# One run a query: attention rows with heads innermost, transposes by DMA, and a reordered last stage

## What was changed

- Rows in memory are now keys x heads, heads innermost. A query's diagonal is then one run of 784 (local) or 752 (class) elements, for the gather and for the scatter; softmax writes P with its zeros into such a run.
- The images of P are rows of 112 x 16 at a pitch of 1808, zero-filled later, in 16 pieces paced by the matmul chunks.
- P is loaded by query, sorted by head (GpSimd for classes, ScalarE for tiles) and transposed by DMA. The transposes of the two layernorm outputs go to the DMA also.
- Tokens of a tile are reordered (by 4), on the host and in the access patterns.
- Softmax is in two halves, and ScalarE's exponential lies between them.
- In STEPS_C the feed-forward layer comes a tile later, in alternating PSUM banks; gating and the last addition are GpSimd's, and six tiles of x are held, not four.

```diff
+ROW = WK * H
+SK = ROW + H
+IMG = TOK * SK
...
 def steps_b():
...
+    for w in range(NU + 1):
+        if w < NU:
+            yield "sort", w, 0
+        if w + 2 < NU:
+            yield "raw", w + 2, 0
...
+        if w:
+            yield "cpv", w - 1, 0
...
 def steps_c():
+    for s in range(NQ + 5):
+        if 0 <= s - 4 < NQ:
+            yield "fin1", s - 4
         if s < NQ:
             yield "pv", s
+        if 0 <= s - 4 < NQ:
+            yield "fin2", s - 4
+        if s + 2 < NQ:
+            yield "sort", s + 2
         if 0 <= s - 1 < NQ:
             yield "op", s - 1
+        if 0 <= s - 3 < NQ:
+            yield "ffn", s - 3
         if 0 <= s - 1 < NQ:
             yield "ln", s - 1
...
+    def sort(e, w, n):
...
+        if n < NU:
+            e.tensor_copy(sv(rk, SRT[n % 2], [128, 16], [1, WK]), sv(rk, RAW[n % 2], [1, 16], [16, WK])).then_inc(S["sp"], 1)
+        else:
+            e.copy(sv(rk, SRT[n % 2], [128, 16], [1, WK]), sv(rk, RAW[n % 2], [1, 16], [16, WK])).then_inc(S["so"], 1)
...
         def scatter(v):
...
+            e.dma_start(out=bass.AP(t["pcimg"], 2 * v * 64 * SK, [[SK, 128], [1, 752]]),
+                        in_=sv(rw1, CP[v % 2], [1, 752])).then_inc(sem, 16)
             for k in range(2):
+                e.dma_start(out=bass.AP(t["plimg"], (2 * v + k) * SK, [[32 * SK, 64], [1, 784]]),
+                            in_=sv(rw1, LP[v % 2], [1, 784], p0=k * 64, np_=64)).then_inc(sem, 16)
...
-            for s0, n, p0, step in CGROUPS:
-                e.dma_start(out=bass.AP(t["pcimg"], v * UNIT + p0 * IMG, [[IMGSKEW, 128], [step * IMG, n], [1, 16]]),
-                            in_=P_[:, s0 * 16:(s0 + n) * 16].rearrange("p (s h) -> p s h", h=16)).then_inc(sem, 16)
...
+        def turn(n):
...
+            e.dma_start_transpose(out=sv(h_, o_, [128, 16], [1, 128]), in_=sv(rk, SRT[n % 2], [1, 2048])
+                                  ).then_inc(S[f"tp{n % 2}"], 16)
...
             if kind == "ln2":
...
+                e.dma_start_transpose(out=sv(ry, (g % 4) * 4096 + (a % 4) * 128, [512, 8], [1, 128]),
+                                      in_=yt(a)).then_inc(S[f"yt{a % 2}"], 16)
...
+            if kind == "pv":
...
+                e.tensor_tensor(GA[tt % 2].rearrange("p (a n) -> p a n", a=8),
+                                AT[tt % 2].rearrange("p (a n) -> p a n", a=8),
+                                sv(ry, GSLOT[g] * 4096 + (tt % 4) * 128, [512, 8], [1, 128]),
+                                ALU.mult).then_inc(S["ga"], 1)
+            elif kind == "fin2":
...
+                e.tensor_tensor(X, X, FO[tt % 2], ALU.add).then_inc(S["fin"], 1)
```

More of the change, by code:

```diff
@@ L79, in steps_a @@
[L79 to L84, removed]
+        work = [("k", g, i) for i in range(8)]
+        if 1 <= g < 4:
+            work += [("v", 4 * (g - 1) + i // 2, i % 2) for i in range(8)]
+        if g >= 3:
+            work += [("q", g, i) for i in range(8)]
+        qk = [("loc", qt, c8) for qt in range((g - 4) * 4, (g - 3) * 4) for c8 in range(2)] if g >= 4 else []
+        per = len(work) // 4
+        for i, st in enumerate(work):
+            if g + 1 < NG:
+                if i % per == 0:
+                    yield "ln1", 4 * (g + 1) + i // per, 0
+                elif i % per == per // 2:
+                    yield "ln2", 4 * (g + 1) + i // per, 0
+            yield st
+            if i % 2 == 1 and qk:
+                yield qk.pop(0)
@@ L85 @@
+SOFT = {}
 for _v in range(NU):
-    SMAX.setdefault(int(2.5 + 1.25 * _v), []).append(_v)
+    SOFT.setdefault(int(5 + 1.15 * _v), []).append(_v)
 def steps_b():
[L91 to L104, removed]
-            yield "gather", v, 0
-        for v in SMAX.get(s, ()):
-            yield "soft", v, 0
-        if s == 24:
+    v2 = -1
+    for s in range(16):
+        if s < 4:
+            yield "loc", 12 + s, 0
+        yield "v", 12 + s, 0
+        if s < 4:
+            yield "loc", 12 + s, 1
+        yield "cqk", s, 0
+        yield "cqk", s, 1
+        yield "v", 12 + s, 1
+        yield "cqs", s, 0
+        for v in SOFT.get(s + 1, ()):
+            yield "gather", v, 0
+        for v in SOFT.get(s, ()):
+            yield "soft1", v, 0
+            if v:
+                yield "soft2", v - 1, 0
+    for w in range(2):
+        yield "raw", w, 0
+    for w in range(3):
+        yield "vc", w, 0
+    gates = [("g", g, i) for g in range(3, 7) for i in range(8)]
+    yield gates.pop(0)
+    yield gates.pop(0)
+    for w in range(NU + 1):
[3 more added lines that the diff above has]
+            yield "raw", w + 2, 0
+        for _ in range(2 if w < 13 else 1):
+            if gates:
+                yield gates.pop(0)
+        if w:
+            yield "cpv", w - 1, 0
+            if w + 2 < NU:
+                yield "vc", w + 2, 0
+        s = 16 + w
+        for v in SOFT.get(s + 1, ()):
+            yield "gather", v, 0
+        for v in SOFT.get(s, ()):
+            yield "soft1", v, 0
+            yield "soft2", v - 1, 0
+            if v == NU - 1:
+                yield "soft2", v, 0
+        if w == 10:
@@ L139 @@
     if _st[0] in ("loc", "cqk"):
-        ROWS[_st] = len(ROWS) // 2
+        ROWS.setdefault(_st[:2], len(ROWS))
 NCHUNK = len(CHUNK)
-ROW_AT = {n: (k, a, 1) for (k, a, c8), n in ROWS.items()}
+ROW_AT = {n: st for st, n in ROWS.items()}
 def on_dve(st):
-    return st[0] == "cpv" or (st[0] == "loc" and (st[1] < 12 or st[2] == 0))
+    return st[0] in ("cpv", "loc")
 FREED = []
 for _st in PAIR:
-    _d = on_dve(_st)
-    FREED.append(("prv" if _d else "pra", 1 + sum(x[0] == ("prv" if _d else "pra") for x in FREED)))
+    _s = "prv" if on_dve(_st) else "pra"
+    FREED.append((_s, sum(x[0] == _s for x in FREED) + 1))
 NQS = 6
 GSLOT = {3: 4, 4: 3, 5: 0, 6: 1}
-NB_ = 6
+NFILL = 16
+NX = 6
 def build_program():
@@ L170, in build_program @@
     din("xs", [TOT, D])
-    for w in ("wk", "wq", "wg"):
-        din(w, [4, 128, 2048])
+    for wname in ("wk", "wq", "wg"):
+        din(wname, [4, 128, 2048])
     din("wv", [2, 128, 4096])
     din("wo", [128, 8192])
[L175 to L180, removed]
+    din("consts", [128, 40])
+    din("brow", [1, 2 * D])
+    din("se2", [128, NS])
+    din("pbm", [NU, 128, NS * H], F16)
+    din("g1", [2, 4, 128, 128])
+    din("g2", [2, 128, 64])
     t["out"] = nc.dram_tensor("out", [TOK, D], F32, kind="ExternalOutput")
     dint("vimg", [TOT * D])
[L183 to L186, removed]
+    dint("simg", [IMG])
+    dint("cimg", [IMG])
+    dint("plimg", [IMG])
+    dint("pcimg", [IMG])
     dint("wbimg", [128 * 8192])
@@ L292, in blk_done @@
[L292 to L300, removed]
+    signal("pj", "qk", "pvl", "op", "ffn")
+    signal("sq", "yn", "pjev", "pra", "ex", "so", "sq1", "sq2", "x2", "sq3", "fo")
@@ new lines, in build_program, with rows_done @@
+    signal("eps", "cst", "bn", "ag", "rstd", "nmr", "prv", "lg", "s1", "mx", "sub", "zs", "rz", "pd",
+           "bias", "mg", "bn1", "ag1", "r1", "x1", "bn2", "ag2", "r2", "m2", "bn3", "ag3", "r3", "m3", "m4")
+    signal("zt", "lpz", "un", "gt", "sp", "ga", "fin")
+    signal("cl", "se", "xa0", "xa1", "xa2", "xa3", "yt0", "yt1", "wk0", "wk1", "wk2", "wk3", "wv0", "wv1",
[3 rows of a table added]
+    for i in range(NX):
+        signal(f"xs{i}", f"o{i}")
+    rows_sem = ("s0", "s1r")
+    UNFOLD_SLOTS = 12
+    def rows_done(n):
+        return S[rows_sem[n % 2]], 32 * (n // 2 + 1)
@@ L316, in pair_banks, with fm_chunk @@
             return 4 + 2 * (m % 2)
-        def fm_chunk(st, weights, sl, oc, g):
+        def fm_chunk(st, weights, g, oc):
             dst = chunk_banks(st)
-            w.wait_ge(S["yev"], 4 * g + 4)
+            for i in range(2):
+                w.wait_ge(S[f"yt{i}"], 16 * (2 * g + 2))
             for ic in range(8):
@@ L518, in act_program @@
                         w.wait_ge(S["gt"], gn - 1)
+                    else:
+                        for i in range(2):
+                            w.wait_ge(*rows_done(2 * NU - 2 + i))
                     e.activation(TH[gn % 2], src, AF.Tanh, bias=gbc[:, b_:b_ + 1], scale=0.5).then_inc(S["pjev"], 1)
                     gn += 1
-            elif kind in ("loc", "cqk") and not on_dve(st):
-                rows(st, b_)
+            elif kind == "cqk":
+                m, n = PAIR[st], ROWS[st[:2]]
+                b = 4 + 2 * (m % 2)
+                w.wait_ge(S["qk"], m + 1)
+                o = row_buffer(st)
+                e.copy(sv(rs, o + 8 * b_, [1, 2], [2, 4], [16, WK]),
+                       sv(ps, b * 512, [512, 2], [WK, 4], [1, WK])).then_inc(S["pra"], 1)
+                if b_:
+                    w.wait_ge(S["pra"], FREED[m][1])
+                    for k in range(2):
+                        e.dma_start(out=bass.AP(t["cimg"], (2 * a + k) * 64 * SK, [[ROW, 64], [1, ROW]]),
+                                    in_=rs[k * 64:(k + 1) * 64, o:o + ROW]).then_inc(S[rows_sem[n % 2]], 16)
             elif kind == "cqs":
-                m, s = PAIR[st], a % NQS
```

(166 more changed lines are left out.)

567 lines of the change are left out of this document (234 added, 333 removed), and 3 rows, old and new, of the table S.

## The computation

```python
x1 = x + layernorm(attn(layernorm(x)))
x2 = x1 + layernorm(ffn(layernorm(x1)))
# attn: q, k, v = h @ qkv_w.T + qkv_b, split in heads
logit[i] = (q . k[n - o_i]) / 8 * (1 + q . scale_embed[i]) + pos_bias[i]   # -inf where n < o_i
p = softmax(logit over the 44 offsets)
out = sum_i p[i] * v[n - o_i] * if_gain[head]
return (out * sigmoid(h @ gate_w.T + gate_b)) @ out_w.T + out_b
# ffn: a 1024 x 1024 matrix unfolded from small tensors, plus a bias
```

## Where the time went without the edit

| What | Reading |
|---|---|
| time, two runs | 907.08 and 908.36 us, median 907.72 |
| profiled execution | 912.85 us; slowest core's span 911.2 us |
| first K chunks in the chain of waits | 45.24 us |
| waits there behind a V store | 13.22 us at 65.65, 14.24 us at 104.47 |
| last chunks of STEPS_A in the chain | 278.10 us |
| last store of scattered P in the chain | 613.73 us |
| class P times V in the chain | 639.28 to about 669 us |
| first output projection in the chain | 674.45 us |
| busy share | PE 70%, VectorE 44%, ScalarE 30%, GpSimd 20% |
| DMA moved | 128.49 MB; HBM read 85.39 MB, written 52.69 MB |

### One profiled run, no edit

One profiled execution on the slowest core, in us unless ns is written; L12 is line 12 of the kernel. 1 busy time (PEld: TensorE's weight loads), 2 busy tenths in 40 slices (PEclk: granted clock), 3 DMA queues, 4 the chain that ended last, 5 costly groups with the idle time before them and its releaser, 6 DMA issues.

```text
span 911.2 us, 13824 instructions; the slowest of 8 cores (901.1 to 911.2 us)
## 1 busy us (share of the span) xinstructions
PE 634.3 (70%) x4896; PEld 326.7 (36%) x4896; DVE 405.1 (44%) x741; ACT 274.9 (30%) x399; POOL 180.2 (20%) x239
## 2 busy tenths in 40 slices
PE   0196969999994776636653083565978877878873
PEld 0143434444442443313321041333544433434431
DVE  1331323355521141552540335275247777777773
ACT  0243334545531433322331011021112223223232
POOL 8000018888201000000000332455310000000000
PEclk9998979999997789767767585778898999999986
DMA  7999984344225677887768988966491543534211
GB/s 129 202 266 335 324 260 140 103 115 146 73 62 102 191 82 119 100 115 110 79 101 188 164 165 96 134 90 177 120 271 30 170 139 122 174 122 139 93 47 46
DMA packets 197438, 128.49 MB, mean 141 GB/s; under 512 B 164952, under 2 KB 165080, under 8 KB 194812
## 3 DMA queue, kind: packets, MB, share of 16 engines
q1 hardware_dynamic: 184460, 77.37, 38.8%
q0 software_dynamic: 11904, 50.14, 22.8%
q10 hardware_dynamic: 1008, 0.11, 0.1%
HBM read 85.39 MB, written 52.69 MB: 152 GB/s over the span
## 4 chain that ended last, share of the span: by engine, by line
PE 28%; DVE 23%; DMA 18%; SPq 16%; issue 8%; ACT 6%; DVEq 1%; ACTq 0%
PE ps L323 19%; DMA rw<-cimg 7%; SPq L870 6%; DMA vimg<-rv 4%; DVE stt L573 4%; DVE stt L574 3%; DVE rw L682 3%; DMA rx<-xs 3%; SPq L873 3%; SPq L857 2%; PE ps L430 2%; PE ps L333 2%; DVE rq L713 2%; ACT rx L545 2%; SPq L868 2%
## 5 line engine op out<-in xcount | busy, mean ns | idle before, releaser
L323 PE MATMUL ps<-ry,rw 128*128 128x512 f16 x960 | 232.3, 398 | 34.7 <-ACT rx L519 33.8
L323 PEld LDWEIGHTS ps<-ry,rw 128*128 128x128 f16 x960 | 93.6, 102 | 151.4 <-issue 59.1
L333 PE MATMUL ps<-rw,ry 128*128 128x512 f16 x448 | 119.8, 422 | 0.0
L387 PE MATMUL ps<-rk 112*64 112x64 f16 x1024 | 66.2, 297 | 50.6 <-DMA rk<-vimg 37.6
L387 PEld LDWEIGHTS ps<-rk 112*64 112x64 f16 x1024 | 56.9, 129 | 64.5 <-issue 64.5
L430 PE MATMUL ps<-rw 128*128 128x512 f16 x256 | 72.6, 434 | 0.0
L534 ACT ACTIVATE rx<-rx 128x704 f32<-128x704 f32 x16 | 12.6, 790 | 181.9 <-DVE rx L603 181.9
L653 DVE COPY ry<-ps 128x1024 f16<-128x1024 f16 x28 | 19.4, 692 | 104.3 <-PE ps L401 104.3
L333 PEld LDWEIGHTS ps<-rw,ry 128*128 128x128 f16 x448 | 44.3, 105 | 58.9 <-issue 21.4
L430 PE MATMUL ps<-rq,rw 128*128 128x512 f16 x256 | 63.7, 394 | 0.0
L372 PE MATMUL ps<-seb,rq 64*64 64x44 f16 x512 | 18.3, 277 | 62.1 <-ACT rs L483 62.1
(11 more groups left out here) (89 smaller groups left out, 811.3 us busy)
## 6 DMA issues: line engine op xcount, KB each, us to landing
rx<-xs SPq DMA_DIRECT2D x28, 512.0 KB, 10.0
plimg<-rq POOLq DMA_DIRECT2D x8, 1024.0 KB, 67.9
pcimg<-rq POOLq DMA_DIRECT2D x8, 1024.0 KB, 99.4
rq<-xs SPq DMA_DIRECT2D x16, 512.0 KB, 5.4
out<-rq SPq DMA_DIRECT2D x16, 512.0 KB, 3.0
vimg<-rv SPq DMA_DIRECT2D x28, 256.0 KB, 5.0
simg<-rs SPq DMA_DIRECT2D x32, 224.0 KB, 3.0
cimg<-rs SPq DMA_DIRECT2D x16, 448.0 KB, 4.0
```

The costliest lines, as they stand in the source:

```text
L323: mm = e.matmul(dst, weights[:, wof:wof + 128], ry[:, sl * 4096 + ic * 512:sl * 4096 + (ic + 1) * 512], start=(ic == 0), stop=(ic == 7))
L333: mm = e.matmul(dst, ry[:, yo:yo + 128], rw2[:, half * 4096 + ic * 512:half * 4096 + (ic + 1) * 512], start=(ic == 0), stop=(ic == 7))
L387: mm = e.matmul(ps[r * 64:(r + 1) * 64, b * 512 + hp * 128 + half * 64:b * 512 + hp * 128 + half * 64 + 64], sv(rk, p + 1024 + h * 64, [1, ...
```

## Measured

Change in run time: +36.2%.

The changed kernel takes 1236.43 us (1236.41 to 1236.46), the kernel before 907.72 us: a ratio of 1.3621, 95% interval 1.3563 to 1.368. It is 36% slower, where 722 us was forecast. The slowest core's span is 1234.8 us (before 911.2), the mean granted clock of the cores 0.75 to 0.76 (before 0.86 to 0.87).

The account below looks back on a forecast made before the run. Prediction: TensorE bounds the kernel to about 282 us, small transfers to 672 us, then VectorE's list in the last stage. Terms 242 + 155 + 105 + 220 gave about 722 us, range 660 to 800 us.

Parts of the forecast that it names:

- The last stage: 12.5 us a tile, with filling and tail 220 us.: Last stage, by tiles: from 14 to 12.5 us a tile as work leaves VectorE's loop; 220 us with filling and tail.
- What remains is TensorE's and VectorE's own work, 9 to 10 us a class: After the first stage, small transfers no longer binding: TensorE's and VectorE's work for 16 classes, about 155 us.
- the small transfers would stop binding: Bound by small transfers until 672 us; one run a query removes most small packets and six of eight scatter instructions.
- The first stage ends near 242 us.: First stage, TensorE-bound once running, to about 282 us before: pacing the zero filling ends it near 242 us.
- The prediction's 40 us for pacing the zero filling: First stage: pacing the fill by chunks gives back about 20 us at the start and 20 us of store waits.
- Gates, sorting and class products at 6.5 us a class, 105 us.: Between class work and last stage: gates, sorting and class products at about 6.5 us a class, 105 us.
- The rival in the prediction, DMA transposes of 15 us each binding every stage for 940 us: All stages: 76 DMA transposes, serial with their loads on one queue, about 940 us; slower by over 2% had chance 0.04.

## Review

### Why the prediction was wrong

**The main cause.** The span grew by 324 us, 176 of them in the last stage, which works by tiles of 128 tokens and went from 196 to 373 us over 15 tiles; one wait made 154 of these 176 us. The second load of x for tile t+3 takes the buffer of tile t-3, whose store is issued one step later than the load. SyncE takes its list in order, so the transposes and the loads of P stood behind this wait; ScalarE's sort stood behind the load, and the square root that VectorE needs behind the sort. Ten of the 15 tiles went round this circle in 29.1 to 32.0 us each, with no engine busy for even half of the time. With the load asked for two tiles later and nothing else changed, the stage took 219 us, 14.6 us a tile, and the kernel 1092.16 us in place of 1236.43.

**"The last stage: 12.5 us a tile, with filling and tail 220 us."** The prediction counted what leaves VectorE's list, and did not follow SyncE's list against the new order of stores: the wait that this made was in no term. That is the step that failed most; the stage and its tail took 422 us. The rest of the term was also too small. It read 14 us a tile before the change, where the merges stand 13.1 us apart; ScalarE's sort took 3.4 us, not 2; and with the load of x mended a tile still needs 14.6 us. The gating that left VectorE's list (0.69 us) made a small operation there wait 2 us for GpSimd, enough for the 1.5 us by which the tile is still longer than before; that this is the cause was not tested.

**"What remains is TensorE's and VectorE's own work, 9 to 10 us a class"** (a class is one of 16 groups of 128 queries). The first half was right, that the small transfers would stop binding, and the second wrong, what binds instead. With the copies out of PSUM writing keys innermost, in PSUM's order (the rows are then not what the gather needs), the class logits took 112.5 us in place of 172.4 before the change, 7.5 us a class. But the change has these copies write heads-innermost rows, as single 16-bit elements 32 bytes apart, and the prediction gave them their old price. On ScalarE they went from 0.91 to 4.11 us and from 0.75 to 3.10 us; two of the first, one of the second and two V evictions of 0.62 us make 12.6 us a class, and the stage took 222.3 us, 14.8 us a class. ScalarE was in no term of this stage. With the copies in PSUM's order and nothing else changed the kernel took 1127.81 us. The counts behind the step were off as well: packets under 512 bytes fell by 27%, from 164,952 to 120,448, where most were to go, and a class keeps three of its eight scatter instructions, not two.

**"The first stage ends near 242 us."** It grew by 93 us, from 311 to 404 us, counted to the first copy of q.scale products, which opens the class logits. The prediction's 40 us for pacing the zero filling was not far off in size: in a kernel with x loaded later, the copies in PSUM's order and the first layernorm's transposes on TensorE, issuing the filling at the start made this stage 31 us longer. But the filling still has to move; paced, the chain of waits there has a V store and three row stores for 77 us. And the 28 transposes by DMA, 256 KB each, took 9.3 us at the median and 33 us at most to land in this stage. Put back on TensorE they gave 35 us alone (26 by the medians of the cores), and 49 us where the row copies were short. The prediction had no term for them, only a rival. With all three edits the stage is still 32 us longer than before; why is not shown.

**"Gates, sorting and class products at 6.5 us a class, 105 us."** The stage of class products and gates stayed at 186 us, before and after, and no edit shortened it. The DMA engines are busy for 0.90 of it in the changed kernel, at 187 GB/s; gathers, scatters, loads and transposes go through one queue in order, with GpSimd's sort of 3.5 us between load and transpose. The term was 81 us too small, and what binds the stage is argued from these readings only: what a shorter queue would give was not tried.

**The rival in the prediction, DMA transposes of 15 us each binding every stage for 940 us**, had the side right and the mechanism mostly wrong. The transposes of P landed in 5.3 to 6.0 us at the median, those of the last layernorm in 3.8 us, and a tile of the last stage took 14.6 us with both still there. The 28 of the first stage cost 35 to 49 us; what those of P cost in the stage of class products was not tried.

**The sum.** Undoing the three (later x, rows in PSUM's order, first transposes on TensorE) brought 1236 to 930 us, a ratio of 0.9955 to the kernel before on the same chip (interval 0.9917 to 0.9993). In that kernel the class logits are 61 us shorter than before, but its rows are not heads-innermost: that a right kernel can have one run a query and short copies at once is not shown. What was forecast for the first stage, the class products and the last stage is not there.

On strided writes the Trainium skill (Advanced Engine Details and Errata, section SBUF Cachelines) says that SBUF is accessed in lines of 16 bytes, and that an access pattern needs at least two hits on a line for full rate. The copies agree in direction: at 32 bytes a step, one element a line, 4.5 and 3.7 times the time of copies in order. The page gives no size for it, and reads at the same step cost less here (below).

### What to carry to other kernels

When stages or buffers are shifted by a step, write down for every in-order queue which step issues each thing it waits for: a prefetch that waits for a store of a later step turns the whole queue behind it into a circle. A layout that makes DMA runs long moves the scattering into the engine that writes the rows; price that copy, on the engine that does it, before counting the transfers saved. Bulk filling that is spread out still meets whatever is stored next to it.

### What the runs showed of the hardware

- Writing 16-bit elements 32 bytes apart cost 4.4 to 4.6 ns an element (4524 ns for 1024 on VectorE, 4114 ns for 896 on ScalarE), against 1.2 and 1.0 ns in order. Reading at that step cost far less, from SBUF in this case: ScalarE's sort, which reads 32 bytes apart and writes in order, took 3398 ns for 1792, or 1.9 ns an element.
- DMA transposes move small packets: without the 28 transposes of 256 KB the packet count fell from 160,641 to 131,220, so each packet held about 250 bytes, by estimate. They landed in 4.2 us at least and 33 us at most; the longest was issued at 177 us, beside two V stores, a load of x and the paced filling.
- A VectorE operation on 128 single elements took 2.17 us, twelve times in the last stage, while GpSimd's gating of 2.11 us ran; the line before the change (0.22 us), then both instructions of one tile. At 1199, 1210 and 1220 us, with no GpSimd instruction beside it, it took 0.22 us in the changed kernel also; and at 1212.92 us, 0.80 us into a GpSimd addition of 2.33 us, it took 1.54 us and ended within 0.01 us of that one. The rows:

```profile
L698 DVE SCALAR_TENSOR_TENSOR stt<-stt 128x1 f32<-128x1 f32 x16 | 3.5, 220 | 1.7
```
```profile
1083.76 2.17 DVE L772 SCALAR_TENSOR_TENSOR stt<-stt 128x1 f32<-128x1 f32 x1
1083.80 2.11 POOL L903 TENSOR_TENSOR rw<-rw,ry 128x1024 f16<-128x1024 f16 x1 [21.69 <-DVE rw L766]
```

The Trainium skill (SBUF — State Buffer, section SBUF: two separate sides) says that VectorE and GpSimd share a pair of SBUF ports as an exclusive lock, taken for a whole instruction, when a VectorE operation reads two SBUF inputs. These two rows agree on the waiting and its length: the small operation ends within 0.02 us of the GpSimd instruction, though VectorE's row starts 0.04 us before GpSimd's. So moving the gating to GpSimd put 2 us back into VectorE's list.
